# Diagonal blocks of a delta-rule solve merged in pairs, a new order of steps, and a rearranged prologue

**Profile.** One profiled execution on the slowest core, in us unless ns is written; L12 is line 12 of the kernel. 1 busy time (PEld: TensorE's weight loads), 2 busy tenths in 40 slices (PEclk: granted clock), 3 DMA queues, 4 the chain that ended last, 5 costly groups with the idle time before them and its releaser, 6 DMA issues.

```text
span 1504.6 us, 42594 instructions
## 1 busy us (share of the span) xinstructions
PE 1171.7 (78%) x15946; PEld 1014.5 (67%) x15946; DVE 1078.4 (72%) x2512; ACT 926.1 (62%) x2804; POOL 773.3 (51%) x723
## 2 busy tenths in 40 slices
PE   1478897979797979888888888888888875188881
PEld 1247786868686868777777777777877765176771
DVE  6686777777777777786868686868786914576664
ACT  1355775767576767676767676767575834166663
POOL 1237464646565565655555656474838332145452
PEclk9989998989798989898989999999998968599996
DMA  5132222221212121212121222222221241422214
GB/s 137 43 66 54 38 56 45 53 55 44 56 42 56 42 57 42 57 42 57 41 57 41 57 46 55 44 65 37 66 41 59 43 120 31 124 59 63 61 51 170
DMA packets 213501, 89.27 MB, mean 59 GB/s; under 512 B 167064, under 2 KB 200734, under 8 KB 212405
## 3 DMA queue, kind: packets, MB, share of 16 engines
q1 hardware_dynamic: 175220, 74.93, 19.8%
q0 software_dynamic: 4544, 8.47, 1.7%
q10 hardware_dynamic: 33536, 3.15, 1.6%
HBM read 65.72 MB, written 23.83 MB: 60 GB/s over the span
## 4 chain that ended last, share of the span: by engine, by line
PE 37%; DVE 26%; issue 18%; ACT 8%; POOL 5%; DMA 2%; SPq 1%; another core or an unknown queue 1%; POOLq 0%; DVEq 0%; ACTq 0%
DVE decay L1173 4%; DVE area L1165 3%; PE rc L1665 3%; PE ob L1694 3%; PE ob L1693 3%; DVE tapA L1162 2%; PE kx L1606 2%; PE ob L1508 2%; PE rc L1674 2%; PE pj L1618 2%; PE rc L1656 2%; DVE area L1183 2%; ACT Gs L856 2%; PE ob L1708 2%; ACT tapA L771 2%
## 5 line engine op out<-in xcount | busy, mean ns | idle before, releaser
L1162 DVE SCALAR_TENSOR_TENSOR tapA<-pj,taps,tapA 128x256 f32<-128x256 f32 x384 | 184.8, 481 | 221.3 <-ACT tapA L771 218.5
L650 POOL TENSOR_TENSOR kq<-tapA,area 128x256 f32<-128x256 f32 x256 | 243.9, 967 | 159.6 <-DVE area L1165 159.5
L771 ACT ACTIVATE area<-pj,taps 128x256 f32<-128x256 f32 x384 | 182.8, 476 | 219.8 <-PE pj L1620 172.7
L1165 DVE SCALAR_TENSOR_TENSOR area<-pj,taps,area 128x256 f32<-128x256 f32 x384 | 182.7, 476 | 0.0
L771 ACT ACTIVATE tapA<-pj,taps 128x256 f32<-128x256 f32 x384 | 181.8, 473 | 0.0
L650 POOL TENSOR_TENSOR vT<-tapA,area 128x256 f32<-128x256 f32 x128 | 92.0, 733 | 165.2 <-DVE area L1165 165.0
L1606 PE MATMUL kx<-kq 128*128 128x128 f32 x1024 | 148.3, 291 | 5.7 <-ACT GTs L861 4.6
L630 POOL TENSOR_TENSOR kq<-kq,area 128x1024 f32<-128x1024 f32 x64 | 150.1, 2356 | 0.0
L1606 PEld LDWEIGHTS kx<-kq 128*128 128x128 f32 x1024 | 134.9, 205 | 17.3 <-issue 14.6
L1618 PE MATMUL pj<-xn_hi,w_hi 128*128 128x259 f16 x384 | 118.4, 308 | 24.9 <-DVE area L1165 19.5
L679 POOL DMA_INDIRECT rows_out<-rhs,e_dst x78 | 82.8, 1061 | 91.4 <-ACT rhs L909 38.4
(11 more groups left out here) (306 smaller groups left out, 3558.4 us busy)
## 6 DMA issues: line engine op xcount, KB each, us to landing
area<-scr_alpha SPq DMA_DIRECT2D x32, 512.0 KB
area<-scr_acum SPq DMA_DIRECT2D x32, 512.0 KB, 3.8
area<-rows_in SPq DMA_DIRECT2D x39, 130.0 KB
scr_n<-area SPq DMA_DIRECT2D x128, 32.0 KB, 1.7
area<-rows_out SPq DMA_DIRECT2D x4, 1024.0 KB, 8.0
rows_in<-rows_in SPq DMA_DIRECT2D x8, 260.0 KB
kq<-in_x SPq DMA_DIRECT2D x4, 512.0 KB, 6.1
blkN<-scr_n SPq DMA_DIRECT2D x32, 64.0 KB, 2.8
```

The source lines that it names most:

```text
L650: nc.gpsimd.tensor_tensor(dst[:, n % H, :], tapA[:, n % RING, :], tapB[:, n % RING, :], ALU.add).then_inc(conv_done, 1)
L771: ins = nc.scalar.activation(dst[:, n % RING, :], pj[n % 2][:, k:k + GT], ACT.Copy, scale=taps[:, t, k:k + 1])
L1162: nc.vector.scalar_tensor_tensor(out=tapA[:, n % RING, :], in0=pj[n % 2][:, 0:GT], scalar=taps[:, order[n], 0:1], in1=tapA[:, n % RING, :] ...
L1165: nc.vector.scalar_tensor_tensor(out=tapB[:, n % RING, :], in0=pj[n % 2][:, 2:2 + GT], scalar=taps[:, order[n], 2:3], in1=tapB[:, n % RING ...
```

**Starting point.**

| | before |
|---|---|
| median of 3 runs | 1503.14 us |
| the profiled execution, its own time | 1506.71 us |
| its span | 1504.6 us |
| TensorE matmuls busy | 1171.7 us (78%) |
| VectorE busy | 1078.4 us (72%) |
| ScalarE busy | 926.1 us (62%) |
| GpSimd busy | 773.3 us (51%) |
| chain that ended last: PE, DVE, issue, ACT | 37%, 26%, 18%, 8% |
| mean granted TensorE clock | 0.90 |

**Task.**

```python
x = x + attn(layernorm(x))            # x: (2, 2048, 128)
x = x + moe(layernorm(x))             # 8 experts, the 2 best for each token, d_ff 512

def attn(h):                          # 8 heads, dk = dv = 128, causal conv of 4 taps on q, k, v
    q, k, v = split(conv(h @ Wqkv)); z = h @ Wz
    beta = sigmoid(h @ Wb); alpha = exp(-exp(A_log) * softplus(h @ Wa + dt_bias))
    for t in range(T):
        S = S * alpha[t]
        S = S + outer(k[t], (v[t] - k[t] @ S) * beta[t])
        o[t] = q[t] @ S
    return (rmsnorm(o) * norm_w * silu(z)) @ Wout
```

**Patch.**

`y16` and `r16` no longer work on one 32-row block with each matmul. The two neighbouring blocks of 64 rows go together: the right-hand operand holds the 16-column blocks side by side (T11), the copy of the product by ScalarE places the two diagonal parts into a zeroed tile (Y16, four instructions instead of one), and the lower 16-blocks come from a tile of their own (R22), which four more DMAs in each round fill. Each of the two steps issues 32 matmuls instead of 64. The product of `r16` goes to the bank kx[1] instead of ob[1]. The list ORDER is a new one throughout.

In the prologue the weights are transferred by ScalarE's queue instead of behind x and the constants; VectorE starts its statistics when half of x is there; the tiles 1, 4 and 6 are normalised by ScalarE; the low halves of the weights, the scaling of `taps` and `ow`, and small constants are computed after the first tile or after all tiles.

```diff
-        blkR = sb("blkR", [128, SUB, SUB])
         prod = sb("prod", [128, 2 * (SUB - 1) * (SUB - 1)])
-        TA = sb("TA", [128, GC * H, SUB])
-        Y16 = sb("Y16", [128, GC * H, SUB])
+        blkR = prod[:, 0:SUB * SUB].rearrange("p (a b) -> p a b", b=SUB)
+        T11 = sb("T11", [128, GC * H, 2 * SUB])
+        Y16 = sb("Y16", [128, GC * H, 2 * BLK])
+        R22 = sb("R22", [128, GC * H, SUB])
...
-            proj.0 sm first.0 ka.0 y16 taps.0 first.1 proj.1 ye re al.0 last.0 r16 taps.1 td.0 v.0.0 taps.2 first.2
-            v.0.1 last.1 taps.3 proj.2 td.1 proj.3 me.1.0 first.3 aq.0 ks.0.0 me.0.0 first.4 ac.0 m.1.0 taps.4
-            first.5 last.2 m.0.0 me.1.1 first.6 proj.4 me.0.1 m.1.1 first.7 diag.0 me.1.2 m.0.1 scan.0 ks.0.1 taps.5
-            first.8 last.3 al.1 m.1.2 rhs.0.0 first.9 proj.5 taps.6 nm.0.0 diag.1 proj.6 me.0.2 m.0.2 st.0.0 taps.7
...
+            proj.0 taps.0 first.0 ka.0 proj.1 taps.1 first.1 y16 ye first.2 xl.0 last.0 proj.2 taps.2 re v.0.0
+            taps.3 td.0 r16 aq.0 taps.4 proj.3 first.3 v.0.1 me.1.0 td.1 last.1 ks.0.0 me.0.0 first.4 al.0 proj.4
+            taps.5 first.5 last.2 ks.0.1 me.1.1 scan.0 m.1.0 me.0.1 m.0.0 first.6 diag.0 me.1.2 proj.5 first.7 m.1.1
+            taps.6 first.8 last.3 ac.0 m.0.1 rhs.0.0 nm.0.0 proj.6 taps.7 first.9 last.4 m.1.2 me.0.2 proj.7 nm.0.1
...
-            if step in ("y16", "r16"):
+            if step == "y16":
                 return "ob", 1
+            if step == "r16":
+                return "kx", 1
...
-                sp.dma_start(x_sb[:, 8 * i:8 * i + 8, :], xt[:, 8 * i:8 * i + 8, :]).then_inc(s_x, 16)
+                sp.dma_start(x_sb[:, 8 * i:8 * i + 8, :], xt[:, 8 * i:8 * i + 8, :]).then_inc((s_x, s_xb)[i // 2], 16)
...
-            sp.dma_start(kflat, qkv_t[:, 0:2048]).then_inc(s_wraw, 16)
-            sp.dma_start(qflat[:, 0:1024], qkv_t[:, 2048:3072]).then_inc(s_wraw, 16)
-            sp.dma_start(qflat[:, 1024:2048], z_t).then_inc(s_wraw, 16)
-            sp.dma_start(vflat[:, 0:16], ab_t).then_inc(s_wraw, 16)
-            sp.dma_start(ow[:, :, :], out_t.rearrange("(h p) d -> p h d", p=128)).then_inc(s_wraw, 16)
...
-                            sp.dma_start(TA[BLK * b:BLK * b + SUB, :, :], a_blocks[b]).then_inc(t_in, 16)
+                            at = SUB * (b % 2)
+                            sp.dma_start(T11[BLK * b:BLK * b + SUB, :, at:at + SUB], a_blocks[b]).then_inc(t_in, 16)
+                            sp.dma_start(R22[BLK * b + SUB:BLK * b + BLK, :, :], r_blocks[b][SUB:BLK, :, SUB:BLK]).then_inc(t_in, 16)
...
+            act.dma_start(kflat, qkv_t[:, 0:2048]).then_inc(s_wraw, 16)
+            act.dma_start(qflat[:, 0:1024], qkv_t[:, 2048:3072]).then_inc(s_wraw, 16)
+            act.dma_start(qflat[:, 1024:2048], z_t).then_inc(s_wraw, 16)
+            act.dma_start(vflat[:, 0:16], ab_t).then_inc(s_wraw, 16)
+            act.dma_start(ow[:, :, :], out_t.rearrange("(h p) d -> p h d", p=128)).then_inc(s_wraw, 16)
+
             act.wait_ge(s_wraw, 80)
 
-            for dst, src in ((w_hi[:, 0:2048], kflat), (w_hi[:, 2048:4096], qflat), (wab_hi[:, :], vflat[:, 0:16])):
+            for dst, src in ((wab_hi[:, :], vflat[:, 0:16]), (w_hi[:, 0:2048], kflat), (w_hi[:, 2048:4096], qflat)):
...
+            act.wait_ge(s_chain, RSTD_DONE + 1)
+
+            def normalise(t, p):
+                if t >= 2:
+                    act.wait_ge(s_xt, t - 1)
+                for j in range(TW):
+                    c = t * TW + j
+                    ins = nc.scalar.activation(xn[p][:, j, :], x_sb[:, c, :], ACT.Identity, scale=rs_all[:, 1, c:c + 1],
+                                               bias=rs_all[:, 2, c:c + 1])
+                ins.then_inc(s_xna, 1)
...
+            for t in range(TILES):
+                if t + 1 in ON_ACT:
+                    normalise(t + 1, (t + 1) % 2)
+                high_half(t, t % 2)
+                if t:
+                    gates_out(t - 1, (t - 1) % 2)
...
-                        nc.scalar.activation(Y16.rearrange("p q j -> p (q j)"), ob[1][:, 0:GC * H * SUB], ACT.Copy).then_inc(y16_sb, 1)
+                        y = ob[1][:, :].rearrange("p (q j) -> p q j", j=2 * SUB)
+                        for b in range(NB):
+                            band, half_ = slice(BLK * b, BLK * b + BLK), b % 2
+                            ins = nc.scalar.activation(Y16[band, :, BLK * half_:BLK * half_ + SUB],
+                                                       y[band, :, SUB * half_:SUB * half_ + SUB], ACT.Copy)
+                        ins.then_inc(y16_sb, 1)
...
-            dve.wait_ge(s_x, 64)
-            dve.wait_ge(s_iota, 1)
-            small = blkN.rearrange("p a b -> p (a b)").bitcast(I32)
-            nc.vector.tensor_scalar(below[:, :], small[:, 0:128], 0.0, None, ALU.is_gt)
-            nc.vector.tensor_copy(consts[:, 0:60], small[:, 128:188])
-            nc.vector.tensor_copy(counts[:, :], small[:, 128:128 + NE])
-            for k, t in enumerate((chosen_at[:, 0, :], chosen_at[:, 1, :], rank_max)):
-                ins = nc.vector.tensor_scalar(t, small[:, 180:180 + NE], float(k + 1 - NE), None, ALU.add)
-            ins.then_inc(s_below, 1)
+            dve.wait_ge(s_x, 32)
             for c in range(NCH):
+                if c == NCH // 2:
+                    dve.wait_ge(s_xb, 32)
...
+            link(nc.vector.scalar_tensor_tensor(out=rs_all[:, 2, :], in0=mv_all[:, :, 0], scalar=-1.0, in1=rs_all[:, 1, :],
+                                                op0=ALU.mult, op1=ALU.mult))
 
             def normalise(t, p):
+                if t >= 2:
+                    dve.wait_ge(s_xt, t - 1)
...
+            dve.sem_inc(s_xlo, 1)
             normalise(0, 0)
-            for i in range(TILES - 2):
-                normalise(i + 1, 1 - i % 2)
-                low_half(i, i % 2)
-            normalise(TILES - 1, 1)
-            low_half(TILES - 2, 0)
-            low_half(TILES - 1, 1)
+            split_weight(0)
+            split_weight(1)
+            low = 0
+            for t in range(2, TILES):
+                while low < t - 1:
+                    low_half(low, low % 2)
+                    low += 1
+                if t not in ON_ACT:
+                    normalise(t, t % 2)
+            for t in range(low, TILES):
+                low_half(t, t % 2)
...
+            split_weight(2)
...
+            dve.wait_ge(s_const, 144)
+            nc.vector.tensor_scalar(taps[:, 0:2 * H, :], taps[:, 0:2 * H, :], 1.0 / WSCALE, None, ALU.mult)
+            nc.vector.tensor_scalar(taps[:, 2 * H:, :], taps[:, 2 * H:, :], -1.0 / WSCALE, None, ALU.mult)
+
+            nc.vector.tensor_scalar(ow[:, :, :], ow[:, :, :], nw[:, 0:1], 0.5 / WSCALE, ALU.mult,
+                                    ALU.mult).then_inc(s_wsplit, 1)
...
+            pe.wait_ge(s_wsplit, 1)
...
                 if step == "y16":
-                    pe.wait_ge(t_in, g * (32 * NB) + 32 * NB)
-                    y = ob[1][:, 0:n].rearrange("p (q j) -> p q j", j=SUB)
+                    pe.wait_ge(t_in, g * (48 * NB) + 48 * NB)
+                    y = ob[1][:, :].rearrange("p (q j) -> p q j", j=2 * SUB)
                     for q in range(GC * H):
-                        for b in range(NB):
-                            r_ = slice(BLK * b, BLK * b + BLK)
-                            ins = mm(y[r_, q], Nm[r_, q // H, q % H, r_], TA[r_, q, :], start=True, stop=True)
-                    ins.then_inc(blk_mm, 1)
+                        for k in (slice(0, 64), slice(64, 128)):
+                            ins = mm(y[k, q], Nm[k, q // H, q % H, k], T11[k, q, :], start=True, stop=True)
                 else:
                     pe.wait_ge(y16_sb, rounds(g))
-                    y = ob[1][:, n:2 * n].rearrange("p (q j) -> p q j", j=SUB)
+                    y = kx[1][:, 0:GC * H * SUB].rearrange("p (q j) -> p q j", j=SUB)
                     for q in range(GC * H):
-                        for b in range(NB):
-                            r_ = slice(BLK * b, BLK * b + BLK)
-                            ins = mm(y[BLK * b:BLK * b + SUB, q], Y16[r_, q, :], Rq[r_, q, BLK * b + SUB:BLK * b + BLK], start=True, stop=True)
-                    ins.then_inc(blk_mm, 1)
+                        for k in (slice(0, 64), slice(64, 128)):
+                            ins = mm(y[k, q], Y16[k, q, :], R22[k, q, :], start=True, stop=True)
+                ins.then_inc(blk_mm, 1)
```

More of the change, by code:

```diff
@@ L190, in preln_delta_moe_kernel @@
         (s_const, s_x, s_stats, s_wraw, s_whi, s_wsplit, s_zero, s_xn, s_xt, s_xhi, s_xlo, s_ab, s_abc, s_chain,
-         s_gate_e, s_gate_u, s_g, s_alpha, s_arow, s_arow_sb, s_crow, s_scr) = sems(
+         s_gate_e, s_gate_u, s_g, s_alpha, s_arow, s_arow_sb, s_crow, s_scr, s_xb, s_xna) = sems(
             "s_const s_x s_stats s_wraw s_whi s_wsplit s_zero s_xn s_xt s_xhi s_xlo s_ab s_abc s_chain "
-            "s_gate_e s_gate_u s_g s_alpha s_arow s_arow_sb s_crow s_scr")
```

(92 more changed lines are left out.)

**Effect.** The edit saved 6.6% of the run time.

The kernel took 1402.14 us, the median of three runs (1399.48 to 1412.51), against 1503.14 us before. The ratio is 0.9343, with a 95% interval from 0.9267 to 0.942. The prediction was 1461 us with a range of 1432 to 1489 us: the direction held, but the gain of 101 us is over twice the 42 us that were forecast.

The account below looks back on a forecast made before the run. It took the rounds' fixed order of engines as the bound, with TensorE stalling in the small-block steps. Savings of 2.4 us over 15 rounds (36 us) and 6 us of prologue gave 1503 - 36 - 6 = 1461 us, range 1432 to 1489 us.

Parts of the forecast that it names:

- The prologue: Before the rounds: weight splits moved behind the first normalisation let it start near 22.5 instead of 30.25 us, counted as 6 us.
- The first step: In y16 and r16: TensorE's holes, together 3.9 us a round, make the other engines stand; ScalarE waits 4.1 us a round.
- The second: Holes in y16 and r16: instructions arrive too slowly for very short matmuls; halving them saves half the holes, 2.0 us a round.
- The third: y16 and r16: about 1 us of matmul time saved; the copy's 1.1 us more is covered by the new order.
- The step that failed: Sum for y16 and r16: 2.4 us a round, over 15 rounds 36 us, the new order counted only as cover.
- The way to the other side: Small transfers and four copies end y16 and r16 2 us later in 15 rounds: about 1527 us; slower had chance 0.07.

**Why the gain was over twice the forecast.**

The measured cause: the new order of the steps is the gain, and the pairs of blocks add nothing that the runs can show. With the new order and the new prologue but the old blocks the kernel took 1394.51 us; with the pairs and the new prologue but the old order it took 1540.92 us, 38 us more than before. The prologue left 1.8 us at the start of the first projection. One move within the order, the load of a residual tile ahead of 10.3 us of row padding in the last round, measured 9.7 us when done alone. The rest lies in the rounds, which went from 72.94 to 67.25 us (67.09 with the old blocks) because TensorE's idle time in one went from 10.6 to 4.7 us.

Point by point, y16 and r16 being the two steps that join 16-row blocks, and holes the idle times between their matmuls that no wait explains:

- The first step was that TensorE's holes in y16 and r16 hold up the other engines. The place was right: 62.5 us of such holes in 16 rounds became 2.2 us. But they were not what the time hung on: with the old blocks in the new order 22.5 us of them stayed, and the gain was as large.
- The second was that the holes come from instructions that arrive more slowly than the short matmuls use them up, so that half the instructions close half of them, 2.0 us a round. The size was close for the pairs alone: 62.5 to 27.2 us, 2.2 us a round. But the holes of y16 had another partner, GpSimd's four scatters of the routing. When only the step with the scatters was moved, from beside y16 to beside r16, the 0.5 us holes went with them. The new order closed 40 us of the holes with no change to the instructions (62.5 to 22.5 us), as y16 now starts about when the fourth scatter runs (at 643.65 us in one round, with that scatter from 643.26 to 644.23 us).
- The third was that about 1 us a round of matmul time is saved, and that the 1.1 us more of the copy is covered. The first half had the wrong sign. A pair's matmuls in y16 take 2.06 us where the four blocks took 1.26 us, and r16 takes 3.60 us in the old order, at a granted clock of 0.50. In the mean of a round the matmuls of the two steps went from 3.8 to 6.4 us in the old order, and from 3.0 to 4.9 us in the new one. In the old order the pairs, with the copy, cost 75.25 - 72.94 = 2.3 us a round net of the holes they close. In the new order they cost 67.25 - 67.09 = 0.2 us, which is within the noise.
- The step that failed is the sum of 2.4 us a round for the two small steps alone, with the new order taken only as a cover for them and put at nothing of its own. (Its terms of 2.0 and 1 us make 3.0 us, and nothing is named for the 0.6 us between.) The pairs that it counted on gave nothing, so that the direction came out right by luck, through a term that it had left out. Over the whole round the order was worth 5.85 us (72.94 to 67.09 us with the old blocks), 88 us in 15 rounds: 4.8 us of it is less idle time of TensorE, 1.1 us is less busy time for the same matmuls. The prediction never priced the wait of TensorE for the scaled output Gs ahead of the transpositions, 47.1 us in 13 rounds, 3.6 us in each, the largest for another engine in the profile before. The new list fills it with 2.1 us of kq matmuls and a projection. Undoing only that move in the kernel after cost 54 us.
- The prologue was put at 6 us. It gave 1.8 us at the first projection. The wait for the last weight did shrink by 9.8 us, but x landed later beside the weights, so the first tile was normalised at 25.33 us and not at 22.5 us.
- The way to the other side was that the small transfers and the four copies delay y16 and r16 by 2 us a round while the new order gives nothing. The run with the old order did become slower, 1540.92 us where 1527 us had been put, by 2.3 us a round. But TensorE's idle time in a round did not grow (9.7 us against 10.6 us); its busy time did, by 3.3 us.

What is shown and what is not: that the order is the cause is shown from both sides. Which of its moves carry it is shown only in part. The first 30 steps of the new list with the old rest made a round 4.3 us longer, and with the new rest 2.5 us shorter; the early kq in the old list made the kernel 41 to 61 us slower than the kernel before that ran beside it. So the moves are worth their time together, and the gain cannot be split into terms that add up. Part of what an order costs or gives is TensorE's clock: the new first 30 steps with the old rest lengthened its busy time by 4.0 us a round for the same matmuls, at a mean granted clock of 0.86 instead of 0.91. Why one order gets the lower clock, and why a scatter makes holes in TensorE's stream, is open; no run here took either apart.

**What to carry to other kernels.**

Where several engines walk one list in order, price a new list by TensorE's idle time in a round (10.6 us here) and by what ends its longest waits, not by the one step that was rewritten; taking the filling out of the longest wait gave back 3.4 of the 5.7 us a round. Look at TensorE's busy time and granted clock beside it: one order here had 0.3 us more idle time in a round and was 4.3 us longer, as the same matmuls took 4.0 us more at 0.86 of the clock instead of 0.91. A step moved into another's wait pays only if the engine that frees its bank has come that far in its own queue: here such a move was worth 54 us in one list and cost 61 us in the other. Test a change of data layout and a change of order apart, as the one can hide that the other costs time.

**What the runs showed of the hardware that was not expected.**

GpSimd's indirect DMAs coincide with holes of about 0.5 us in TensorE's stream of very short matmuls: four scatters of 0.97 us, some 1.3 us apart, and 4 to 5 holes in y16, which moved to r16 when the scatters were moved there (up to seven holes of r16 in a round). The last holes end about 1 us after the last scatter's row has ended. The Trainium skill, in "Perfetto Trace Analysis", section "DMA Instruction — SWDGE (GPSIMD)", says that the row of such a DMA ends when its descriptors are made and not when its data have moved. That fits holes that outlast the row, but no run here shows the movement by itself. Not every hole needs a scatter: r16 had holes of 1.6 and 2.9 us in the first two rounds of the kernel before, which have none, and the pairs closed these.

Smaller blocks can be the faster ones. y16 as 128 records on 32x32 tiles took 1.26 us, 9.8 ns a record, and as 64 records on 64x64 tiles 2.06 to 2.12 us, 32 to 33 ns a record. Those matmuls have 32 columns and not 16, but r16, with 16 columns in both, shows the same: 1.26 us as 128 records where it had no hole, 2.04 us as 64 records. The Trainium skill, in "TensorE: Matmul & The Clock Gate", section "Part 3: Packing small matmuls — row/col tiling", says that a weight load overlaps matmuls in flight only where its row group differs. Four row groups against two agree with these numbers in direction.

The same small matmuls take longer at the lower of the two clock levels. r16 as pairs took 2.04 us at a granted clock of 1.00 in the first round of the kernel after, and 3.60 us at 0.50 (1.2 GHz) in the run that kept the old order, where TensorE had been busy for only 0.41 of the 1.68 us before it. y16 as pairs took 2.06 us at 1.00 and, in the first round of that run, after 2.70 us of idle time, 3.63 us at 0.50.
